# Two-sequence Mamba-like block: a new order for five engine programs and the PSUM bank table

**Profiler page.** One profiled execution on the slowest core, in us unless ns is written; L12 is line 12 of the kernel. 1 busy time (PEld: TensorE's weight loads), 2 busy tenths in 40 slices (PEclk: granted clock), 3 DMA queues, 4 the chain that ended last, 5 costly groups with the idle time before them and its releaser, 6 DMA issues.

```text
span 190.0 us, 3115 instructions; the slowest of 8 cores (187.9 to 190.0 us)
## 1 busy us (share of the span) xinstructions
PE 159.2 (84%) x1042; PEld 129.8 (68%) x1042; DVE 148.1 (78%) x288; ACT 113.6 (60%) x206; POOL 99.1 (52%) x105
## 2 busy tenths in 40 slices
PE   3889986599446999969989949969899497999994
PEld 1256864366225987958779848857689496888993
DVE  1979899959999997999999899689845456222852
ACT  2269999395819999997059527555569512122700
POOL 6520599108900830889758934650499988600000
PEclk9969999659985999995699999999999979999999
DMA  4872116300197710033450520000000000000006
GB/s 122 191 213 3 3 1 188 132 3 0 27 192 168 255 54 0 5 57 55 124 155 0 152 71 3 0 0 5 0 0 3 0 0 0 0 0 3 0 11 210
DMA packets 25439, 11.45 MB, mean 60 GB/s; under 512 B 17552, under 2 KB 24144, under 8 KB 25424
## 3 DMA queue, kind: packets, MB, share of 16 engines
q1 hardware_dynamic: 23312, 11.00, 23.4%
q10 hardware_dynamic: 2112, 0.26, 0.9%
HBM read 6.53 MB, written 1.05 MB: 40 GB/s over the span
## 4 chain that ended last, share of the span: by engine, by line
DVE 31%; PE 22%; POOL 14%; issue 13%; ACT 10%; DMA 5%; SPq 4%; DVEq 0%; ACTq 0%; POOLq 0%
DVE tf_all L1338 5%; DVE rows L1356 4%; DMA TFK<-wi_t 4%; DVE unit_sum L1367 4%; POOL uz_parts L590 3%; PE ps_a L1538 3%; POOL uz L571 3%; PE ps_a L1539 3%; DVE yw L1200 3%; POOL w_lo L564 3%; PE ps_a L1718 2%; SPq L364 2%; DVE bc L1246 2%; PE ps_a L1546 2%; DVE TH L1315 2%
## 5 line engine op out<-in xcount | busy, mean ns | idle before, releaser
L571 POOL TENSOR_TENSOR uz<-yw,uz 128x512 f32<-128x512 f32 x8 | 14.8, 1862 | 18.7 <-DVE yw L1200 18.7
L1538 PE MATMUL ps_a<-xrh,w_hi 128*128 128x512 f32 x40 | 18.3, 459 | 6.9 <-DVE bc L1246 2.3
L716 ACT ACTIVATE hk<-sf,b1s,w 128x512 f32<-128x512 f32 x16 | 12.7, 808 | 14.7 <-DVE b1s L1129 7.9
L1539 PE MATMUL ps_a<-xrh,w_lo 128*128 128x512 f32 x40 | 17.6, 439 | 0.0
L1367 DVE SCALAR_TENSOR_TENSOR unit_sum<-hk,w,unit_sum 128x512 f32<-128x512 f32 x15 | 15.1, 1009 | 2.5 <-ACT hk L716 2.3
L1538 PEld LDWEIGHTS ps_a<-xrh,w_hi 128*128 128x128 f32 x40 | 8.6, 214 | 10.6 <-issue 8.0
L1546 PE MATMUL ps_a<-xrl,w_hi 128*128 128x512 f32 x40 | 12.4, 412 | 0.0
L1356 DVE TENSOR_SCALAR rows<-res,hr 128x256 f32<-128x256 f32 x8 | 9.6, 1263 | 2.9 <-POOL hr L602 2.9
L1338 DVE TENSOR_TENSOR tf_all<-X,tf_all 128x512 f32<-128x512 f32 (+3 forms) x16 | 11.7, 789 | 0.0
L535 POOL TENSOR_TENSOR SF<-S,SF 128x512 f32<-128x512 f32 x2 | 3.0, 1481 | 14.3 <-DVE S L1283 14.3
L1539 PEld LDWEIGHTS ps_a<-xrh,w_lo 128*128 128x128 f32 x40 | 8.7, 217 | 1.7
(11 more groups left out here) (384 smaller groups left out, 550.8 us busy)
## 6 DMA issues: line engine op xcount, KB each, us to landing
rows<-wgu_t SPq DMA_DIRECT2D x1, 1408.0 KB, 8.2
rows<-x SPq DMA_DIRECT2D x4, 256.0 KB, 5.3
TFK<-wi_t SPq DMA_DIRECT2D x2, 512.0 KB, 6.4
TFK<-tf_all SPq DMA_DIRECT2D x4, 256.0 KB, 4.0
rows<-x SPq DMA_DIRECT2D x2, 512.0 KB, 5.8
wd<-wd_t SPq DMA_DIRECT2D x1, 768.0 KB, 6.6
SFK<-SF SPq DMA_DIRECT2D x12, 64.0 KB, 2.1
TFK<-tf_all SPq DMA_DIRECT2D x4, 192.0 KB, 3.5
```

The source lines that it names most:

```text
L571: pool_tt(zs[b][:, :, at], yw[:, w % 2], zs[b][:, :, at], ALU.mult).then_inc(ev["yg_done"][b], 1)
L716: act(hk[:, r % 2], sf[:], ACT.Relu, bias=b1s[:, r:r + 1], scale=w1[:, r:r + 1]).then_inc(ev["unit_ready"], 1)
L1538: mm(ps[:], w_hi[:, k, at], xrh[:, k], start=(k == 0), stop=False)
L1539: mm(ps[:], w_lo[:, k, at], xrh[:, k], start=False, stop=False)
```

**Timings so far.**

| | before |
|---|---|
| time, median of 3 runs (lowest to highest) | 192.72 us (191.75 to 193.16) |
| profiled execution, time | 191.76 us |
| profiled execution, span of the slowest core | 190.0 us |
| spans of the 8 cores | 187.9 to 190.0 us |
| TensorE / VectorE / ScalarE / GpSimd busy | 159.2 / 148.1 / 113.6 / 99.1 us |
| largest share of the chain that ended last | VectorE 31%, TensorE 22%, GpSimd 14%, issue 13% |

**Computes.**

```python
xn = layernorm(x)
h  = xn + mixer(rmsnorm(xn))                 # 8 heads of 64, state 16, causal conv of 4 taps
hn = rmsnorm(h)
block = h + (silu(hn @ gate.T) * (hn @ up.T)) @ down.T        # FFN 704
units = (sum_j relu((xn @ Win + bin) * W1_j + b1_j) * W2_j + b2) @ Wout + bout   # 64 x 16 inner
out = x + block + units

def mixer(v):
    z, uBC, dt = split(v @ in_proj.T)
    u, B, C = split(silu(causal_conv4(uBC)));  B, C normalised;  dt = softplus(dt + bias)
    # per head and step, A = exp(A_log):
    w  = (w - dt * A * ys + dt * B * u) / (1 + dt**2 * A)
    ys = ys + dt * w
    o  = ys . C
    return ((o + D * u) * silu(z)) @ out_proj.T
```

**Modification.** Every engine's list of calls and the bank table stand in a new order; LAST_PROJECTED, the name of the projection that ScalarE awaits before it overwrites xrh, follows the new order. No operation, tile or shape differs. Sync's list of transfers is unchanged. GpSimd's list, and cuts of the others:

```diff
-LAST_PROJECTED = "u1"
+LAST_PROJECTED = "z3"
 BANK_JOBS = {
...
-    "k0": [("u3", 0), ("u0", 1), ("K21", 1), ("tU2", 1), ("K30", 1), ("g4", 0), ("down2", 0)],
+    "k0": [("BC", 0), ("z3", 0), ("z2", 1), ("K01", 0), ("inc0", 0), ("tS2", 0), ("K20", 0), ("O2", 0),
+           ("tS0", 1), ("inc0", 1), ("hnT0", 0), ("v0", 0), ("g3", 0), ("hnT0", 1), ("g3", 1), ("v4", 1),
+           ("down2", 1)],
...
# GpSimd
+            clear_outputs()
             half_scales(0)
+            clear_sources(3)
             half_scales(1)
-            clear_outputs()
             row_ratios()
-            layer_norm_scales(1)
-            source_differences(0)
-            clear_sources(3)
             clear_sources(2)
             clear_sources(0)
+            clear_sources(1)
+            layer_norm_scales(1)
+            norms(0)
+            source_differences(0)
             output_differences(0)
-            norms(0)
-            clear_sources(1)
             source_envelopes(0)
...
             source_features(1)
+            gate(0, 0)
+            gate(0, 1)
+            gate(0, 2)
+            gate(0, 3)
             source_products(1)
             state_sources(1)
-            gate(0, 0)
-            gate(0, 1)
             split_gate_up(0, 2)
             split_gate_up(0, 1)
-            gate(0, 2)
-            gate(0, 3)
             split_gate_up(0, 0)
...
             hidden_scale(0)
             down_low_parts()
             gate(1, 0)
+            gated_low_parts(0)
             gate(1, 1)
-            gated_low_parts(0)
             out_low_parts()
             gate(1, 2)
+            gated_low_parts(1)
+            inner_low_parts(0)
             gate(1, 3)
-            inner_low_parts(0)
-            gated_low_parts(1)
+            inner_low_parts(2)
             gated_low_parts(2)
-            inner_low_parts(2)
-            residuals(0)
             gated_low_parts(3)
             inner_low_parts(1)
             inner_low_parts(3)
+            inner_low_parts(4)
             hidden_scale(1)
-            inner_low_parts(4)
-            inner_low_parts(5)
-            output_bias(0)
             residuals(1)
             output_bias(1)
+            inner_low_parts(5)
+            residuals(0)
+            output_bias(0)
...
# VectorE, second sequence prepared and first sequence's windows
-            scale_features(0)
-            mask_kernel(0, 0, 0)
+            window(0, 1)
+            read_side(1)
+            mask_kernel(0, 2, 1)
+            time_products(1)
+            window(0, 0)
...
# TensorE, first projections
             project_low(0, "dt")
-            project_high(0, "u3")
-            project_high(0, "z3")
             project_high(0, "BC")
             project_low(0, "BC")
-            project_high(0, "z2")
+            project_high(0, "u1")
+            project_high(0, "u2")
+            project_high(0, "u3")
+            project_high(0, "u0")
             project_high(0, "z0")
...
```

More of the change, by code:

```diff
@@ L962, in _ @@
             high_parts(TOKENS)
-            high_parts(GATES)
[L964 to L968, removed]
+            layer_norm(0)
+            constants()
+            step_sizes(0)
+            spreader()
+            softplus(0)
+            high_parts(GATES)
+            tap(0, "BC")
             features(0)
-            tap(0, "BC")
             logarithms(0)
@@ L973, in _ @@
             tanh(0)
-            gate_input(0, 1)
+            gate_input(0, 0)
             arctan(0)
-            gate_input(0, 2)
+            tap(0, "u3")
             table("silu")
             silu_bc(0)
-            gate_input(0, 0)
+            gate_input(0, 1)
             squares(0)
+            tap(0, "u1")
             high_bc(0)
+            gate_input(0, 2)
+            token_squares(0)
             inputs(1, 0)
-            tap(0, "u1")
-            token_squares(0)
+            tap(0, "u0")
             inputs(1, 1)
[L986 to L989, removed]
             trig(0)
@@ L992, in _ @@
             source_exponentials(0)
-            tap(0, "u3")
+            gate_input(0, 3)
+            read_input(0)
+            tap(0, "u2")
+            state_exponentials(0)
+            exponentials(0)
             layer_norm(1)
-            tap(1, "u3")
             tap(1, "BC")
-            exponentials(0)
-            state_exponentials(0)
+            first_sources_by_head()
             step_sizes(1)
@@ L1001, in _ @@
             softplus(1)
-            first_sources_by_head()
-            logarithms(1)
-            gate_input(1, 2)
             tap(1, "u2")
             source_by_step(0, 0)
+            tap(1, "u3")
+            logarithms(1)
+            gate_input(1, 1)
+            table("silu")
+            silu_bc(1)
+            gate_input(1, 2)
+            silu_u(0)
+            gate_input(1, 3)
+            gate_input(1, 0)
+            squares(1)
+            tanh(1)
+            tokens(0, 0)
+            high_bc(1)
             table("tanh")
-            tanh(1)
-            gate_input(1, 1)
             arctan(1)
[L1011 to L1017, removed]
             tokens(0, 1)
             token_squares(1)
-            gate_input(1, 3)
-            silu_z(0)
             source_by_step(0, 1)
-            trig(1)
+            read_input(1)
             table("log")
             source_exponentials(1)
-            read_input(1)
-            state_exponentials(1)
+            table("silu")
+            trig(1)
+            silu_z(0)
             source_by_step(0, 2)
-            scale_gate_up(0)
+            tokens(0, 2)
+            table("log")
+            exponentials(1)
+            tap(1, "u0")
             tap(1, "u1")
             tokens(0, 3)
-            tokens(0, 2)
-            exponentials(1)
-            tap(1, "u0")
+            scale_gate_up(0)
+            state_exponentials(1)
             gate_up_high_parts(0)
@@ L1038, in _ @@
             silu_z(1)
+            gate_up_high_parts(1)
             unit(0)
             unit(1)
+            silu_u(1)
             hidden_squares(0, 0)
-            gate_up_high_parts(1)
+            hidden_squares(0, 1)
             source_by_step(1, 0)
+            tokens(1, 0)
+            tokens(1, 1)
             down_high_parts()
-            silu_u(1)
-            hidden_squares(0, 1)
-            tokens(1, 0)
             source_by_step(1, 1)
-            tokens(1, 1)
             unit(2)
+            unit(3)
+            out_high_parts()
+            unit(4)
             normed_hidden(0, 0)
-            unit(3)
-            source_by_step(1, 2)
-            unit(4)
+            unit(5)
             normed_hidden(0, 1)
             tokens(1, 2)
[L1057 to L1061, removed]
+            source_by_step(1, 2)
             unit(6)
@@ L1064, in _ @@
             unit(8)
-            gates(0, 0)
+            gated_high_parts(0)
             unit(9)
             unit(10)
+            gates(0, 0)
             inner_high_parts(0, 0)
+            gated_high_parts(1)
+            gates(0, 2)
             unit(11)
+            tokens(1, 3)
             unit(12)
+            inner_high_parts(0, 2)
             unit(13)
+            unit(14)
             gated_high_parts(2)
[L1073 to L1077, removed]
             gates(0, 1)
             gates(0, 4)
+            gated_high_parts(3)
+            unit(15)
+            inner_high_parts(0, 1)
+            gates(0, 3)
             unit_outputs(0)
-            gates(0, 3)
-            inner_high_parts(0, 1)
-            last_gate(0)
             inner_high_parts(0, 3)
             unit_outputs(1)
+            last_gate(0)
             inner_high_parts(0, 4)
+            hidden_squares(1, 0)
             inner_high_parts(0, 5)
-            hidden_squares(1, 0)
             hidden_squares(1, 1)
@@ L1092, in _ @@
             gates(1, 0)
+            inner_high_parts(1, 0)
+            gates(1, 2)
             gates(1, 1)
-            gates(1, 2)
             gates(1, 3)
-            inner_high_parts(1, 0)
+            inner_high_parts(1, 2)
+            last_gate(1)
+            inner_high_parts(1, 1)
             gates(1, 4)
-            inner_high_parts(1, 2)
-            inner_high_parts(1, 1)
-            last_gate(1)
             inner_high_parts(1, 3)
@@ L1399, in _ @@
             low_weights(TOKENS)
+            row_statistics(1)
+            step_inputs(0)
+            steps(0)
             low_weights(GATES)
-            step_inputs(0)
-            row_statistics(1)
-            steps(0)
             normed_rows(1)
@@ L1409, in _ @@
             low_parts(1, 0)
+            low_parts(1, 1)
+            source_weights(0)
+            convolution(0, "u0", "u1")
             token_norms(0)
-            low_parts(1, 1)
-            convolution(0, "u0", "u1")
+            convolution(0, "u2", "u3")
             read_side(0)
-            source_weights(0)
+            scale_features(0)
             time_products(0)
-            convolution(0, "u2", "u3")
             time_features(0, 0)
```

(273 more changed lines are left out.)

**Estimate beforehand.** VectorE was taken to bound most of the first two thirds, TensorE the last forty microseconds. Gains of 3.0 + 1.3 = 4.3 us less 0.4 for new waits gave 192.7 - 3.9 = 188.8 us, range 184.0 to 193.6.

**Effect.** Faster: a run takes 8.2% less time than it did.

The kernel after takes 176.91 us, median of 4 runs (175.43 to 179.11), against 192.94 us for the kernel before beside it. The ratio is 0.918 with a 95% interval of 0.900 to 0.935: faster by 8%. The profiled execution took 177.97 us, its slowest core 176.2 us, all cores 169.7 to 176.2 us. The prediction said 188.8 us. In some executions a few cores are granted a lower clock and take longer; the ratios compare executions without it.

The account below looks back on a forecast made before the run.

Parts of the forecast that it names:

- The angle stage: First sequence, VectorE's tensor_scalar and four scans: clears and differences move away, so it shrinks by 3.3 us, 3 counted.
- the sum, 3.0 + 1.3 = 4.3 us: Whole kernel: 3.0 us from the first sequence's angle stage plus 1.3 from the second sequence's row scaling, before new waits.
- first sequence's row scaling: VectorE's scaling of the first sequence's rows: down-weight low parts still follow the hidden scale, so nothing was counted.
- second sequence's row scaling: VectorE could save some 3.9 us beside GpSimd's moved wide work; TensorE waited only 1.3 us, so 1.3 counted.
- New waits: Between engines, in the rewritten bank table: to give back about a tenth or more of the gain, taken as 0.4 us.
- The prediction's way to the other side: TensorE waits for banks drained later, two or three waits up to 3 us each: 195.5 us; slower by over 1%, 0.17.

Follow-up runs that it names:

- the full replacement: Kernel before, old order, all GpSimd wide operations from the feature stage on replaced by narrow ones of about equal length: 173.53 us in the profiled execution.

**Why the prediction had the sign and the mechanism right, and the size wrong.**

The main cause of the gain: VectorE and GpSimd stop each other when both want SBUF, and the new order leaves less of it. Call stretch what a VectorE instruction took above its least time in any trace, where that is over 150 ns. The kernel before had about 26 us of it on its slowest core, the kernel after has 6 to 9. The kernel went from 192.9 to 176.9 us. With GpSimd's wide operations replaced by narrow ones of about equal length, and every queue in its old order, the profiled execution took 173.5 us; the new order with the same replacement took 172.4. So the order by itself is worth 1 to 2 us, and the stops that it avoids are most of the 16.

- The angle stage (a tensor_scalar and four scans of VectorE) was to shrink by 3.3 us: it went from 1.91 + 3.23 to 0.41 + 1.37 us, by 3.4. That 3 us of it would count in the time was not shown: all of the feature stage's stretch taken out alone, 7.9 us with the angle stage in it, brought 2.1 us on the slowest core and about 4 on the cores at the usual clock.
- The step that failed is the sum, 3.0 + 1.3 = 4.3 us: it held the two places of stretch that had been looked up and took them for all. Beyond them, one accumulation took 2.8 us instead of 0.7 beside wo_lo, one row scaling 3.5 instead of 0.34 beside wd_lo (low parts of the output and down weights, each one wide GpSimd operation), eight features 6.9 instead of 3.3 beside gates and splits, and there were some ten more. VectorE's busy time fell by 17.6 us, four times the sum.
- For the first sequence's row scaling the prediction counted nothing, since the down-weight low parts still follow the hidden scale. The row scaling fell from 4.31 us to 1.13, but the wd_lo operation hit an accumulation instead, which took 3.9 us in place of 0.7. So VectorE saved nothing there, as was said; TensorE's wait for these rows went from 2.6 to 2.2 us.
- For the second sequence's row scaling (5.33 us before, 1.14 after) the prediction counted 1.3 us, because TensorE had waited only 1.3 us for those rows. This term was mis-sized. That the wait was short only because TensorE was itself late is argued; the stage is measured. From one row scaling to the next the kernel took 47 us before, with TensorE idle 5.8 us of it, and 37 after, idle 0.5; the other 4.7 us there are matmuls that the new order does in the neighbouring stages. With the gates, splits, low parts, residuals and bias alone replaced in the old order, all the matmuls stayed in this stage: it took 39 us, idle 0, and the whole kernel 181.5 us at an unchanged clock. Waits that each looked small added up in one queue.
- About half of the gain lies ahead of all this, where the prediction had only the angle stage: the first sequence's features were complete at 90.4 us before and at 81.7 after, and the cores ended at 189.6 and 172.4, medians of the 8 cores.
- New waits were to give back 0.4 us. No net loss showed, since with the wide work gone the new order was 1 to 2 us ahead of the old; the five lists and the bank table changed together. GpSimd's new list alone in the old kernel made it 198.5 us: TensorE waited 10.3 us in one piece for products of the second sequence that now stood behind four gates in GpSimd's queue. The prediction's way to the other side was new waits for banks of up to 3 us each; this wait is larger, and it is for a result of GpSimd.
- A part of the stretch did not count at all. Before, the eight features took 6.91 us on four cores and 3.29 on the other four, and these two groups ended at medians of 189.8 and 189.4 us.

The clock is not the main cause. 181.5 us was reached at a granted clock of 0.922 to 0.942, where the kernel before had 0.919 to 0.944. The slowest core of the kernel after took 176.2 us at 0.932, that of the kernel before 190.0 at 0.928. The other cores of the kernel after ended 3 to 6.5 us before that one, at 0.950 to 0.990: a part of their gain can be the clock. In the full replacement it was 0.960 to 0.980, and a part of those 18 us may be that. How much, no run tells.

**What to carry to other kernels.**

Where a least and a longest time of the same instruction differ by several times, take the sum over all instructions of the engine before sizing a change, not the two worst examples: VectorE's busy time against the sum of count x least time gives it. If two engines stop each other, put one engine's wide work beside the other's gaps, its small work or its work with one input in PSUM; and move all queues and the table of buffers together, since a list changed alone can cost more than it saves (198.5 us here, against 192.8 with the old lists). To price such a collision, replace one side by work of equal length that does not hold the other engine up, and leave the order alone. Look at the clock when you do: with all the wide work replaced it was 0.960 to 0.980 here, and 0.919 to 0.944 in the kernel before.

**What the runs showed of the hardware.**

The narrow power operations of GpSimd last long and did not hold VectorE up. With GpSimd's wide work replaced by them, a chain on 4 to 16 columns ran for 7.65 us while a 128x512 tensor_scalar took 0.41 us and four scans 1.37; the same two took 1.91 and 3.23 us beside clears and wide differences. The page "SBUF — State Buffer" of the Trainium skill, section "Who interferes with whom", has the pair held for the whole instruction; for these the measurement says otherwise.

Beside wide work VectorE's end follows GpSimd's. In the kernel before, the last of the four scans ended 0.28 us behind the last difference (31.38 and 31.10 us), and the tensor_scalar 0.28 us behind the last of three clears (28.12 and 27.84). By the profile the tensor_scalar started at 26.21 us, while the second clear ran, and the third clear only at 26.88: with wide operations back to back, VectorE was held past the next one too.

What VectorE reads decides too. In the timelines before, VectorE's convolution step, with one full-width input in PSUM and one in SBUF, takes its usual 0.74 us beside a GpSimd product, and a step with two SBUF inputs its usual 0.70 us beside a clear that only writes; VectorE's rows first, then GpSimd's:

```profile
33.20 0.70 DVE L1324 TENSOR_TENSOR V<-V,kk 128x516 f32<-128x516 f32 x1
...
47.78 0.74 DVE L1246 SCALAR_TENSOR_TENSOR uz<-ps_k,cw,uz 128x510 f32<-128x510 f32 x1
```

```profile
33.17 0.95 POOL L496 MEMSET SFK<- 128x1024 f32 x1
...
47.39 1.17 POOL L542 TENSOR_TENSOR SF<-SF,sn 128x512 f32<-128x512 f32 x1
```

The tensor_scalar with one SBUF input, however, took 1.91 us beside clears. The same section of that page has all three: no contention with at most one SBUF input outside the two-port modes, none between two SBUF inputs and a GpSimd operation that only writes, and tensor_scalar among the operations that can enter a two-port mode. The trace agrees with the durations; it does not show the mode.
